# Moving VectorE's small operations and the negated row maxima to GpSimd and ScalarE in a three-layer attention kernel

### Which function is being tuned?

```python
# layer 0
xn = group_norm(x2, gn_w, gn_b)
qkv = einsum('oc,bct->bot', qkv_w, xn) + qkv_b
weight = softmax((q * scale)^T (k * scale));  a = einsum('bts,bcs->bct', weight, v)
x = (x2 + proj_w @ a + proj_b) / sqrt(2)
# layer 1, on tokens
t = t + attn(layer_norm(t))        # causal mask, softmax, w_proj, b_proj
# layer 2
y = layer_norm(t);  y = y + depthwise_conv3(y) + pos_b
q, k, v = split(y @ qkv_w.T + qkv_b)
_, idx = top_k(q k^T, 16)
attn = softmax over the 16 chosen keys;  t = t + (attn v) @ wo_w.T + wo_b
```

### What was edited?

- Negated maxima: VectorE's two operations become three on GpSimd (negate in float32, round to bfloat16, subtract). The row maxima get four buffers instead of two.
- The reciprocal of the softmax sums becomes a power of -1 on GpSimd.
- The residual of the attn and ffn layers: ScalarE adds the bias and writes to `mix_t`, GpSimd adds that to the stream.
- The outer taps of the three-point convolution: ScalarE multiplies, GpSimd adds.
- The bias of V is no longer added to V: multiplied once with the projection it is part of the projection's bias, and ScalarE copies V out of PSUM in all layers.
- The variance goes out of PSUM by ScalarE, and GpSimd adds epsilon.
- The planner: one conv head later in the opening, other weights of slots and passes, epilogues one slot later, `negate` planned as costing VectorE nothing, and looser bounds on when a head's Q and K are fetched.

The diff, cut to its core:

```diff
-ORDER = ["conv"] * 15 + ["attn"] * 8 + ["conv"] * 11 + ["ffn", "attn", "attn", "conv"] * 6 + ["ffn", "attn", "conv"] * 60
+        "pos_w0", "pos_w1", "pos_w2", "pos_b", "ffn_qb", "ffn_kb", "ffn_pb", "conv_vb", "ffn_vb")
+
+
+
+ORDER = ["conv"] * 14 + ["attn"] * 8 + ["conv"] * 12 + ['ffn', 'attn', 'attn', 'conv'] * 6 + ["ffn", "attn", "conv"] * 60
...
     g = s // TILES
-    return 0.35 + {"conv": 1.2, "attn": 0.9, "ffn": 2.1}[HEAD[g].kind]
+    return 0.6 + {"conv": 1.2, "attn": 0.8, "ffn": 1.6}[HEAD[g].kind]
 
 
 def pass_cost(b, name, u):
     if name == "max":
         return 1.15 if b.kind == "conv" else 0.1 + 0.14 * (u + 1)
-    return 0.35 if name == "negate" else 1.3
+    return 0.001 if name == "negate" else 1.3
...
-def v_steps(engine):
-    return (("project_v", 0, 1, ((engine, "v_out", 0, READ),)), ("project_v", 1, 1, ((engine, "v_out", 1, READ),)))
+V = (("project_v", 0, 1, (("act", "v_out", 0, READ),)), ("project_v", 1, 1, (("act", "v_out", 1, READ),)))
 
 
 LAYER_NORM = (
     ("centre", 0, 0, (("act", "centred_out", 0, READ),)),
     ("centre", 1, 1, (("act", "centred_out", 1, READ),)),
-    ("variance", None, 1, (("dve", "variance_out", None, READ), ("pool", "rsqrt", None, 1.4), ("pool", "diagonals", None, 1.5))),
+    ("variance", None, 1, (("act", "variance_out", None, READ), ("pool", "variance_eps", None, 1.4), ("pool", "rsqrt", None, 1.41), ("pool", "diagonals", None, 1.5))),
     ("scale", 0, 3, (("act", "scale_out", 0, READ), ("pool", "rescale", 0, 1.9))),
     ("scale", 1, 1, (("act", "scale_out", 1, READ), ("pool", "rescale", 1, 1.9))),
 )
@@ -269,17 +268,17 @@
     "conv": ((None, None, 0, (("dve", "channel_moments", None, 0.9),)),
              ("group", None, 1, (("dve", "group_variance", None, READ), ("pool", "gn_rsqrt", None, 1.4),
                                  ("dve", "group_scale", None, 1.9), ("act", "group_out", None, 1.95))),
-             (None, None, 2, ())) + Q + K + v_steps("dve"),
-    "attn": LAYER_NORM + ((None, None, 1, ()),) + Q + K + v_steps("act"),
-    "ffn": LAYER_NORM + ((None, None, 2, (("act", "convolve_own", None, 0.9), ("dve", "convolve_others", None, 1.5))),
-                         (None, None, 1, ())) + Q + K + v_steps("dve"),
+             (None, None, 2, ())) + Q + K + V,
+    "attn": LAYER_NORM + ((None, None, 1, ()),) + Q + K + V,
+    "ffn": LAYER_NORM + ((None, None, 2, (("act", "convolve_own", None, 0.9), ("pool", "convolve_others", None, 1.5))),
+                         (None, None, 2, ())) + Q + K + V,
 }
...
         chain.order = len(epilogues)
+        chain.added = sum(c.kind != "conv" for c in epilogues.values())
         epilogues[kind, image] = chain
-        engine = "act" if kind == "conv" else "dve"
-        beats = EPILOGUE[:2] + tuple((name, half, gap, ((engine, "residual", half, READ),)) for name, half, gap, _ in EPILOGUE[2:])
-        _, end, spots = place(chain, beats, turn_step(g) + 1)
+        add = () if kind == "conv" else ("residual_added",)
+        beats = EPILOGUE[:2] + tuple((name, half, gap, (("act", "residual", half, READ),)
+                                      + tuple(("pool", job, half, READ + 0.1) for job in add)) for name, half, gap, _ in EPILOGUE[2:])
+        _, end, spots = place(chain, beats, turn_step(g) + 2)
         chain.ready = spots[2] + 1
...
-        assert end <= need, (kind, image, begun, end, need)
+        assert end <= need + FETCH - 3, (kind, image, begun, end, need)
+        chain.end = end
...
-    _s = max(first_pass(_b) - FETCH, TILES * (_b.g - STACKS + 1))
-    assert _s <= first_pass(_b) - 3
+    _s = max(first_pass(_b) - FETCH, TILES * (_b.g - STACKS + 1), PROLOGUES[_b.kind, _b.image].end + 0.01)
+    assert _s <= first_pass(_b) - 2.9
...
-    [(begin, name, b, u, 0) for begin, _, b, name, u in PASSES]
-    + [(turn_step(b.g) + READ + 0.05, "invert", b, 0, 0) for b in HEAD]
+    [(begin, name, b, u, 0) for begin, _, b, name, u in PASSES if name != "negate"]
     + STEPS["dve"])
-POOL_ORDER = by_slot([(turn_step(b.g) + READ + 0.1, "normalise", b, 0, 0) for b in HEAD] + STEPS["pool"])
+POOL_ORDER = by_slot(
+    [(turn_step(b.g) + READ + 0.05, "invert", b, 0, 0) for b in HEAD]
+    + [(turn_step(b.g) + READ + 0.1, "normalise", b, 0, 0) for b in HEAD]
+    + [(begin, name, b, u, 0) for begin, _, b, name, u in PASSES if name == "negate"]
+    + STEPS["pool"])
...
+            def invert(b, _):
+                pool.wait_ge(rows_ready, b.g + 1)
+                nc.gpsimd.tensor_tensor(inv_sum[:, b.g % 2, :], rows[:, b.g % 2, :, D], neg_one[:], ALU.pow).then_inc(inv_ready, 1)
+
+            def residual_added(c, half):
+                pool.wait_ge(residual_out, 2 * c.added + half + 1)
+                x = stream[:, c.image, columns(half)]
+                nc.gpsimd.tensor_tensor(x, x, mix_t[:, columns(half)], ALU.add).then_inc(stream_ready, 1)
+
+            def convolve_others(c, _):
+                pool.wait_ge(own_made, 3 * c.image + 2)
+                nc.gpsimd.tensor_tensor(mixed[:, 1:T], mixed[:, 1:T], squared[:, 1:T], ALU.add).then_inc(convolved, 1)
+                pool.wait_ge(own_made, 3 * c.image + 3)
+                pool.wait_ge(convolved, 2 * c.image + 1)
+                nc.gpsimd.tensor_tensor(mixed[:, 0:T - 1], mixed[:, 0:T - 1], centred[:, 0:T - 1], ALU.add).then_inc(convolved, 1)
+
+            def negate(b, _):
+                if b.kind == "ffn":
+                    pool.wait_ge(first_best, TILES * (b.rank + 1))
+                    top = best[:, b.rank % 2, :, 0]
+                else:
+                    pool.wait_ge(x_used, TILES * (b.rank + 1))
+                    top = rowmax[:, b.rank % 4, :]
+                n = NEGATED[b.g]
+                if n:
+                    pool.wait_ge(negmax_ready, n)
+                nc.gpsimd.tensor_scalar(neg_top[:], top, -1.0, None, ALU.mult).then_inc(neg, 1)
+                if b.g >= 4:
+                    pool.wait_ge(maxrow_ready, b.g - 3)
+                pool.wait_ge(neg, 2 * n + 1)
+                nc.gpsimd.tensor_copy(negmax[:, b.g % 4, :, 0], neg_top[:]).then_inc(neg, 1)
+                pool.wait_ge(neg, 2 * n + 2)
+                nc.gpsimd.tensor_tensor(negmax[:, b.g % 4, :, 1], neg_top[:], negmax[:, b.g % 4, :, 0], ALU.subtract)\
+                    .then_inc(negmax_ready, 1)
+
+            def variance_eps(c, _):
+                pool.wait_ge(var_read, c.norm + 1)
+                nc.gpsimd.tensor_scalar(rstd_t[:, 0, :], rstd_t[:, 0, :], EPS[c.kind], None, ALU.add).then_inc(var_eps, 1)
+
             def rsqrt(c, _):
-                pool.wait_ge(var_read, c.norm + 1)
+                pool.wait_ge(var_eps, c.norm + 1)
                 nc.gpsimd.tensor_tensor(rstd_t[:, 1, :], rstd_t[:, 0, :], neg_half[:], ALU.pow).then_inc(rstd_made, 1)
 
...
-                    act.wait_ge(proj_ready, 2 * c.order)
+                    act.wait_ge(stream_ready, 2 * c.order)
...
             def residual(c, half):
                 act.wait_ge(proj_ready, c.half(half))
-                nc.scalar.activation(stream[:, c.image, columns(half)], side[:], ACT.Identity, bias=conv_pb[:], scale=2.0 ** -0.5)\
-                    .then_inc(stream_ready, 1)
+                if c.kind == "conv":
+                    nc.scalar.activation(stream[:, c.image, columns(half)], side[:], ACT.Identity, bias=proj_b[:, 0:1],
+                                         scale=2.0 ** -0.5).then_inc(stream_ready, 1)
+                else:
+                    nc.scalar.activation(mix_t[:, columns(half)], side[:], ACT.Identity, bias=proj_b[:, c.n:c.n + 1])\
+                        .then_inc(residual_out, 1)
 
...
+            def variance_out(c, _):
+                act.wait_ge(var_ready, c.norm + 1)
+                nc.scalar.activation(rstd_t[:, 0, :], side[:, 0:2 * TILES:2], ACT.Copy).then_inc(var_read, 1)
+
...
             def convolve_own(c, _):
                 act.wait_ge(scaled, 2 * c.norm + 2)
                 nc.scalar.activation(mixed[:], normed[:], ACT.Identity, bias=col("pos_b"), scale=own_w[:]).then_inc(own_made, 1)
+                nc.scalar.activation(squared[:, 1:T], normed[:, 0:T - 1], ACT.Copy, scale=col("pos_w0")).then_inc(own_made, 1)
+                nc.scalar.activation(centred[:, 0:T - 1], normed[:, 1:T], ACT.Copy, scale=col("pos_w2")).then_inc(own_made, 1)
...
+            nc.vector.tensor_copy(proj_b[:, 1:2], col("attn_pb")).then_inc(set_up, 1)
+            dve.wait_ge(bias_ready, 1)
+            nc.vector.tensor_scalar(proj_b[:, 0:1], side[:, 0:1], col("conv_pb"), 2.0 ** -0.5, ALU.add, ALU.mult).then_inc(set_up, 1)
+            nc.vector.tensor_scalar(proj_b[:, 2:3], side[:, 2:3], col("ffn_pb"), None, ALU.add).then_inc(set_up, 1)
             nc.vector.tensor_scalar(own_w[:], col("pos_w1"), 1.0, None, ALU.add).then_inc(set_up, 1)
-            dve.wait_ge(set_up, 6)
+            dve.wait_ge(set_up, 9)
 
...
-                nc.vector.reduce_max(rowmax[:, b.rank % 2, u:u + 1], flat[BUFFER[b.g, u][0]][:, 0:w], AX_X).then_inc(x_used, 1)
```

(107 more changed lines are left out.)

### What did one profiled run look like?

The page is one execution under the profiler, slowest core; times in us unless marked ns, Lnnn a source line. Parts: engine busy times, 40 slices in busy tenths (PEclk is TensorE's granted clock), DMA queues, the critical chain, the costliest instruction groups (busy, mean ns, idle before and its releaser), DMA issues.

```text
span 3934.4 us, 67265 instructions
## 1 busy us (share of the span) xinstructions
PE 3230.3 (82%) x26256; PEld 1366.9 (35%) x26256; DVE 3512.2 (89%) x4853; ACT 2511.0 (64%) x4289; POOL 388.5 (10%) x365
## 2 busy tenths in 40 slices
PE   6999988888988888888888888888787877777777
PEld 2334333333333333333333333333333333333323
DVE  4756588888999999999989999999999999999996
ACT  4786767566766767666676666666665655554444
POOL 1020212001110101110010100101010100010000
PEclk9999999999999999999999999999998889886767
DMA  2220212001020101101011100101001100001000
GB/s 92 82 99 26 89 57 85 25 25 49 21 94 17 57 25 47 61 21 57 17 58 57 49 25 21 63 17 57 25 29 46 47 19 22 17 17 33 22 1 6
DMA packets 76443, 165.17 MB, mean 42 GB/s; under 512 B 8928, under 2 KB 9312, under 8 KB 76128
## 3 DMA queue, kind: packets, MB, share of 16 engines
q1 hardware_dynamic: 75264, 159.42, 12.1%
q10 hardware_dynamic: 864, 1.45, 0.1%
HBM read 81.14 MB, written 79.69 MB: 41 GB/s over the span
## 4 chain that ended last, share of the span: by engine, by line
DVE 52%; PE 30%; issue 10%; ACT 8%; DMA 0%; POOL 0%; ACTq 0%; SPq 0%; DVEq 0%; POOLq 0%
DVE picked L829 12%; DVE picked L837 10%; DVE rowmax L818 10%; DVE best L822 9%; DVE next_best L833 8%; PE score L942 7%; PE o_acc L987 6%; PE score_t L968 6%; ACT p_exp L683 3%; ACT unpicked L688 2%; PE side L1053 1%; PE side L1048 1%; ACT qstack L693 1%; PE side L1007 1%; PE score_t L974 1%
## 5 line engine op out<-in xcount | busy, mean ns | idle before, releaser
L683 ACT ACTIVATE p_exp<-score_t 128x512 f32<-128x512 f32 (+3 forms) x2816 | 1516.8, 568 | 793.8 <-PE score_t L974 534.1
L942 PE MATMUL score<-kstack,qstack 96*128 96x512 bf16 (+3 forms) x2816 | 890.3, 392 | 536.9 <-DVE picked L829 277.8
L968 PE MATMUL score_t<-qstack,kstack 98*128 98x512 bf16 (+3 forms) x2816 | 1069.3, 395 | 99.1 <-ACT p_exp L683 86.2
L818 DVE TENSOR_REDUCE rowmax<-score 128x1 f32<-128x1024 f32 (+7 forms) x1024 | 994.0, 977 | 172.4 <-PE score L942 99.8
L987 PE MATMUL o_acc<-p_exp,v 128*17 128x256 f32 (+4 forms) x12288 | 930.6, 377 | 0.0
L688 ACT ACTIVATE unpicked<-picked 128x1024 bf16<-128x1024 f32 x512 | 539.7, 1054 | 155.7 <-DVE picked L837 154.6
L822 DVE MAX8 best<-score 128x8 f32<-128x1024 f32 x512 | 625.1, 1221 | 3.0 <-PE score L942 2.7
L833 DVE MAX8 next_best<-picked 128x8 f32<-128x1024 f32 x512 | 622.2, 1215 | 0.0
L829 DVE MATCH_REPLACE8 picked<-best,score 128x1024 f32<-128x1024 f32 x512 | 621.3, 1213 | 0.0
L837 DVE MATCH_REPLACE8 picked<-next_best,picked 128x1024 f32<-128x1024 f32 x512 | 618.5, 1208 | 0.0
L942 PEld LDWEIGHTS score<-kstack,qstack 96*128 96x128 bf16 x2816 | 211.4, 101 | 887.3 <-DVE picked L829 362.3
(11 more groups left out here) (88 smaller groups left out, 1795.8 us busy)
## 6 DMA issues: line engine op xcount, KB each, us to landing
qstack<-q_rows SPq DMA_DIRECT2D x192, 192.0 KB, 2.7
kstack<-k_rows SPq DMA_DIRECT2D x192, 192.0 KB, 3.1
q_rows<-qparts SPq DMA_DIRECT2D x24, 768.0 KB, 3.5
k_rows<-kparts SPq DMA_DIRECT2D x24, 768.0 KB, 3.3
q_rows<-qparts SPq DMA_DIRECT2D x24, 512.0 KB, 4.5
k_rows<-kparts SPq DMA_DIRECT2D x24, 512.0 KB, 4.2
q_rows<-qparts SPq DMA_DIRECT2D x24, 256.0 KB, 4.8
k_rows<-kparts SPq DMA_DIRECT2D x24, 256.0 KB, 4.7
```

Source lines behind the costliest of these rows:

```text
L683: nc.scalar.activation(p_exp[:, s % RING, half * HALF + lo:(half + 1) * HALF], score_t[:, u % 2, lo:HALF], ACT.Exp, scale=SCALE[b.kind]).t ...
L818: nc.vector.reduce_max(rowmax[:, b.rank % 2, u:u + 1], flat[BUFFER[b.g, u][0]][:, 0:w], AX_X).then_inc(x_used, 1)
L942: ins = nc.tensor.matmul(dst[:, half, 0:w], q, kstack[0:ROWS, to, half * HALF:half * HALF + w], start=True, stop=not masked)
L968: ins = nc.tensor.matmul(dst[:, lo:HALF], k, qstack[0:ROWS_M, to, half * HALF + lo:(half + 1) * HALF], start=True, stop=not (diagonal or b ...
```

### How fast was the old version?

| | before |
|---|---|
| median of 3 runs | 3939.44 us (3933.48 to 3941.12) |
| the profiled execution | 3936.23 us, span 3934.4 us |
| TensorE (PE) busy | 3230.3 us, 82% of the span |
| VectorE (DVE) busy | 3512.2 us, 89% |
| ScalarE (ACT) busy | 2511.0 us, 64% |
| GpSimd (POOL) busy | 388.5 us, 10% |
| granted TensorE clock, mean | 0.917 of full speed |
| chain that ended last | DVE 52%, PE 30%, issue 10%, ACT 8% |

### What did the forecast say?

VectorE was taken to bound the kernel from about 400 us on. Busy time of 115 us plus 30 us of idle time, nothing for the opening, made about 145 us won: 3795 us, range 3700 to 3885.

### Did it help?

The kernel now needs 2.8% less time.

| | before | after |
|---|---|---|
| median | 3938.95 us (4 runs) | 3826.66 us (3825.94 to 3828.29, 4 runs) |
| ratio after/before | | 0.9718, 95% interval 0.9701 to 0.9734 |
| span of the profiled execution | 3934.4 us | 3825.3 us |
| VectorE busy | 3512.2 us | 3375.8 us |
| VectorE idle (span less busy) | 422.2 us | 449.5 us |

The kernel became 2.8% faster, by 112.3 us; 145 us were forecast, and 3827 lies inside the range. The profiled spans differ by 109.1 us.

The account below looks back on a forecast made before the run.

Parts of the forecast that it names:

- Where VectorE bounds the kernel: From about 400 us on VectorE was taken as the bound: 93% busy at 1400 us, 99% at 3400 us.
- The step that the opening is worth nothing: In the opening VectorE is only 60% busy, so nothing is won there.
- The busy time, 115 us: Behind 1000 us, some 115 us of VectorE's busy time in the removed operations was counted fully as won.
- A third of the idle time, 30 us: Behind 1000 us, about 100 us of VectorE's idle time ahead of removed operations; a third counted, 30 us.
- waits for scores and buffers would return: In VectorE's queue these waits return as the pace rises some 5%, so idle time counts only a third.
- ScalarE and GpSimd are not the bound: ScalarE takes over some 65 us, reaching 64%; GpSimd gets 315 us of powers and some 200 more, not the bound.
- The way to the slower side: Negations queued on GpSimd reach TensorE late; each of 192 heads loses about 1 us, giving 3987 us; slower has chance 0.08.

### Why was the prediction right in direction and range, and too large in size?

**The main cause.** The kernel became 112 us faster (3939 to 3827) because the small operations left VectorE's in-order queue in the part of the run where VectorE sets the pace, and because the passes were planned anew for the lighter queue. Undone one at a time, the negations cost 41 us, the reciprocals 31, the residuals with V 22, and the old planning weights 31. These sum to 125, more than 112, so the parts overlap; the convolution's taps and the variance were not tried alone. The new order of heads and the new slot weights put into the kernel before gave nothing (3939 us), so they pay only together with the moves; part of the 31 us may belong to the planned cost of a negation, which was put back with the weights and not tried alone.

**Where VectorE bounds the kernel: right, but not from 400 us on.** The forecast placed the gain behind the opening. Up to the 31st head (536 us) the kernel after is 1 us late, and between the 31st and the 175th head 108 us are won. The forecast's "from about 400 us" was early: from 400 to 600 us in the kernel before TensorE was 92% busy and VectorE 72% (us, then PE, PEld, DVE, ACT, POOL, clock, DMA):

```profile
400.00:600.00 200.00, 184.14 (x1224) 68.81 (x1223) 144.03 (x177) 136.79 (x237) 42.74 (x31) 0.94 0.22 74
```

The step that the opening is worth nothing was right in sum but not in its parts: GpSimd's negations cost 9.4 us up to the 19th head, against the same kernel with the negations on VectorE.

**The busy time, 115 us: too large.** The forecast counted as won the 115 us of small operations that it saw behind 1000 us. Read again there, their rows come to 127 us, with 107 us of idle time ahead of them (100 in the forecast). Behind the 55th head (988 us) VectorE's busy time fell by 96.5 us (2791.4 to 2694.8), less than either sum. The forecast added the durations of rows, but these overlap: with 192 reciprocals of 0.19 us that wait for nobody, 36 us by rows, VectorE was only 14.6 us longer busy, and the kernel 5.5 us slower. Over the whole span the removed rows come to 182 us and the busy time fell by 136.

**A third of the idle time, 30 us: this step failed.** The forecast counted as won a third of the 100 us that VectorE stood idle ahead of the small operations. In the same stretch behind the 55th head VectorE's idle time fell by 5 us (141.6 to 136.7), and in the middle it stayed the same (187.6 and 187.1 us). The forecast said that waits for scores and buffers would return, and they did, in full: over the whole span the waits before row maxima, first searches and first removals rose from 192 to 399 us. So 96.5 + 5 = 101 us stand against the 145 of the forecast behind that head; 11 us had been won before it, which were in no term of the forecast, and they make up the 112.

**But the account by labels misleads about causes.** "Busy time less, idle time the same" reads as if only the work had counted. The runs say otherwise. The reciprocals put back, which wait for ScalarE, cost 31 us; 192 more that wait for nobody cost 5.5. So about 26 of the 31 us go with the wait, though the profile showed 167 us of it ahead of them: most of that wait takes the place of waits that the passes have otherwise (399 us before the three groups of passes without it, 273 with it). The powers that GpSimd no longer made in the first of these two kernels are a second difference that was not tried alone. The negations hardly waited and cost 41 us for 78 us of busy time, since 37 us of idle time shrank in exchange. So one microsecond of VectorE's busy time was worth 0.4 us of kernel time where the reciprocals waited for nobody (5.5 of 14.6) and 0.5 us with the negations (41 of 78), in a queue that is 93% busy; by rows it was 0.15 (5.5 of 36) and 0.45 us (41 of 91).

**The planner: not in the sum.** The forecast had no term for the new weights. With all operations on their new engines but the old weights, the kernel took 3857.7 us, 31 us more, with VectorE as busy and 30 us more idle. The moves with the old weights are thus worth 81 us (3939 less 3858), the new weights the rest. That the total came as near to the forecast as 112 against 145 us is in part luck: what the forecast added up were the moves alone, and they gave 81.

**ScalarE and GpSimd are not the bound: right.** GpSimd's busy time rose by 515 us, as forecast (315 us for the powers and 200 for the rest); a power took 1.66 us. ScalarE's operations that are new come to 63 us by rows, near the 65 of the forecast, but its busy time rose by 34 us. GpSimd stands at 24% of the span and ScalarE at 67%. TensorE came to 87% at 1400 to 2800 us (sum of the seven stretches of 200 us: 1214 us; 84% and 1174 us before), not to 90%.

**The way to the slower side: its mechanism is there, its size is not.** The forecast named as the strongest rival that negations on GpSimd reach TensorE late and cost each head 1 us. They do reach it late: TensorE's transposes of them waited 20 us for GpSimd in the whole span, and in the opening a head took 10.37 us against 9.93 with the negations on VectorE. That is 0.44 us and not 1 us for a head, and only where TensorE has no slack; from the 31st head on the move won 46.6 us.

**VectorE and GpSimd side by side.** With the negations back on VectorE, 17 of their 384 operations were held, each until 0.02 to 0.03 us behind the end of a GpSimd operation; one subtraction of two SBUF tiles, 0.17 us otherwise, lasted 1.98 us beside a GpSimd operation of 2.15 us. Together they took 26 us more than at their groups' medians; in the kernel before ten such operations took 11 us more, so a part of what the negations cost on VectorE is GpSimd's doing. The Trainium skill, "SBUF — State Buffer", section "Who interferes with whom", states that a VectorE instruction with two SBUF inputs contends with a GpSimd instruction that reads SBUF, and that one with at most one SBUF input, outside of the 2-port modes, does not. The trace agrees on the first with that subtraction. It agrees on the second in the passes: the 512 second searches, which read one SBUF tile, took 1215 ns in the mean before and 1214 after, with GpSimd 388 or 904 us busy. Nine of the 17 held operations had one SBUF input, though: they fit the statement only if they ran in a 2-port mode, and which mode they ran in is not shown. The Trainium skill, "SBUF — State Buffer", section "Summary: rules for kernel authors", states for two SBUF inputs beside a reading GpSimd instruction that the second one to issue "fully blocks" until the first finishes; the trace agrees, as GpSimd's operation started 0.19 us ahead of the subtraction and the two ended 0.02 us apart.

### What carries over to other kernels?

An operation in the queue of the bounding engine costs by what it holds up: ask first which other engine it waits for, and only then how long it is, since a short one between long passes overlaps them (each reciprocal of 189 ns added 76 ns of busy time here). Take neither the sum of the rows nor the idle time before them as the gain; here, where TensorE was 84% busy, the idle time came back before the passes. When operations leave such a queue, plan the order anew (31 us here, slot weights and the negation's planned cost together) and look at the stretch where another engine is the bound, because the slower engine's latency is paid there (0.44 us for each head in the opening here).

### What did the runs show of the hardware that was not expected?

- A small VectorE operation can last ten times its usual time beside a GpSimd operation: 1.98 us for a 128x8 subtraction that takes 0.17 us otherwise. Of 384 negating operations put back on VectorE 17 were longer than 1.35 times their group's median. Among them are also negations with one input (128x8, float32 to bfloat16, 0.15 us otherwise, 1.98 us four times). None of 192 reciprocals on VectorE (128x8, float32) was longer than 1.35 times their median.
- 192 additional reciprocals on VectorE, at 189 ns a row, cost 5.5 us of time, 29 ns each.
- A power of 128x8 elements takes GpSimd 1.66 us, its multiplication by -1 of the same size 0.24 us.
